# VectorE's wait for the late radial inputs, in the first or the eighth pass of the second layer

**Trace summary.** The page is one execution under the profiler, slowest core; times in us unless marked ns, Lnnn a source line. Parts: engine busy times, 40 slices in busy tenths (PEclk is TensorE's granted clock), DMA queues, the critical chain, the costliest instruction groups (busy, mean ns, idle before and its releaser), DMA issues. The chain is left out here.

```text
span 4716.6 us, 85042 instructions
## 1 busy us (share of the span) xinstructions
PE 3318.5 (70%) x19280; PEld 2225.1 (47%) x19408; DVE 2944.6 (62%) x10829; ACT 1866.4 (40%) x4263; POOL 3082.7 (65%) x3172
## 2 busy tenths in 40 slices
PE   6965556666666666666667487777777777778777
PEld 5823335555555555555555244344433444334445
DVE  8846667777777777777402266666666666666663
ACT  1331115555555555555787132222222222222222
POOL 3027777777777777777500377777777777777773
PEclk7576657887888777877886699999999999999998
DMA  8244446666666555555542422222222222222224
GB/s 287 101 171 157 148 154 228 216 214 221 227 224 215 184 191 192 186 180 189 175 142 72 78 58 58 57 58 58 58 58 58 58 58 58 58 58 58 58 58 107
DMA packets 329778, 611.97 MB, mean 130 GB/s; under 512 B 78099, under 2 KB 185923, under 8 KB 329731
## 3 DMA queue, kind: packets, MB, share of 16 engines
q1 hardware_dynamic: 229010, 399.20, 26.2%
q0 software_dynamic: 100720, 212.29, 15.1%
HBM read 393.11 MB, written 218.09 MB: 130 GB/s over the span
## 5 line engine op out<-in xcount | busy, mean ns | idle before, releaser
L580 POOL DMA_INDIRECT gmem<-xtab,gidx x1568 | 1517.8, 968 | 808.3 <-issue 745.7
L665 POOL DMA_INDIRECT slots<-msg,sidx x1564 | 1521.3, 973 | 643.2 <-issue 444.9
L830 ACT ACTIVATE gmem<-iota,arena 128x128 f32<-128x128 f32 x2000 | 621.4, 390 | 283.9 <-DMA arena<-slots 262.8
L1583 PE MATMUL bank<-arena,gmem 128*128 128x128 f32 x4000 | 661.1, 327 | 83.0 <-ACT gmem L835 80.8
L1147 DVE TENSOR_TENSOR coef_mem<-gmem,st_edge 128x384 f32<-128x384 f32 x392 | 222.4, 567 | 756.4 <-DMA gmem<-xtab,gidx 756.4
L1583 PEld LDWEIGHTS bank<-arena,gmem 128*128 128x128 f32 x4000 | 591.7, 232 | 102.7 <-ACT gmem L835 49.1
L1593 PE MATMUL bank<-coef_mem 128*128 128x128 f32 x3136 | 538.7, 327 | 73.5 <-DMA coef_mem<-ytab 62.6
L845 ACT COPY msg<-bank 128x512 f32<-128x512 f32 x392 | 227.1, 579 | 800.1 <-PE bank L1593 476.6
L1232 DVE TENSOR_REDUCE dupd<-rk 128x4 f32<-128x200 f32 x393 | 201.3, 512 | 533.0 <-DMA slots<-msg,sidx 519.6
L1593 PEld LDWEIGHTS bank<-coef_mem 128*128 128x128 f32 x3136 | 489.7, 238 | 81.2 <-issue 75.8
L1671 PE MATMUL bank<-coef_mem 128*32 128x256 f32 x3136 | 507.8, 403 | 0.0
(11 more groups left out here) (208 smaller groups left out, 5205.6 us busy)
## 6 DMA issues: line engine op xcount, KB each, us to landing
arena<-slots SPq DMA_DIRECT2D x250, 544.0 KB
arena<-tyb SPq DMA_DIRECT2D x99, 512.0 KB
arena<-dlb SPq DMA_DIRECT2D x99, 512.0 KB
slots<-zero SPq DMA_DIRECT2D x30, 1360.0 KB
coef_mem<-ytab SPq DMA_DIRECT2D x392, 64.0 KB
gmem<-xtab,gidx POOLq DMA_INDIRECT x1568
slots<-msg,sidx POOLq DMA_INDIRECT x1564
slots<-zero SPq DMA_DIRECT2D x1, 13328.0 KB, 38.5
```

The source lines that it names most:

```text
L580: pool.indirect_dma_start(gat[:, s % slots, i, :], None, tab, IX(ap=gidx[:, s % RING, i:i + 1], axis=0)).then_inc(got[k][s % slots], 16)
L665: pool.indirect_dma_start(slots, IX(ap=sidx[:, q % TPS, i:i + 1], axis=0), msg_out[:, q % TPS, i, :], None).then_inc(sent[q % TPS], 16)
L830: last = nc.scalar.activation(node_hot[:, g % 2, i, :], iota[:, :], ACT.Abs, bias=mbuf[:, k, j, P:P + 1])
L1583: last = T.matmul(bank[4 + k % 2][:, k // 2 * P:(k // 2 + 1) * P], node_hot[:, g % 2, i, :], mbuf[:, k, j, 0:P], start=(j == 0), stop=(j = ...
```

**Timings so far.**

- time, median of 3 runs: 4750.12 us
- the profiled execution, its own time: 4718.42 us
- its span: 4716.6 us
- granted TensorE clock, mean: 0.843
- busy: TensorE / VectorE / ScalarE / GpSimd: 70% / 62% / 40% / 65%
- gathers of the second layer (L580), first to last start: 2601.4 to 4644.7 us

**Reference program.**

```python
x = clip(r / R_MAX, 0, 1)                          # r = edge_weight, 200000
emb = exp(-0.5 * ((x[:, None] - centers) / sigma) ** 2) * NB ** 0.5 * (r <= R_MAX)[:, None]
h = silu(emb @ mlp_w0 + mlp_b0)
h = silu(h @ mlp_w1 + mlp_b1)
w = (h @ mlp_w2 + mlp_b2).reshape(-1, 4, MUL)      # MUL = 32
ss, vv = xs[senders], xv[senders]                  # the gathers
m0 = w[:, 0] * ss;  m1 = w[:, 1] * ss * Y1;  m2 = w[:, 2] * vv
m3 = w[:, 3] * (einsum('emc,ec->em', vv, Y1) / SQ3)
out = segment_sum(concat(m0..m3), receivers) @ W_out   # then the residual is added
```

**Change tried.** VectorE's loop over the 49 passes of the second layer becomes two loops over the same body: passes 0 to 6 and passes 7 to 48. The wait for `emb_ld2` leaves the body and stands between them. Pass j bounds block j + 1, so block 8 is bounded in pass 7. The other branch (`Else`) is unchanged.

```diff
                 dve.wait_ge(added["f1"][0], 16 * ADD_LEAD)
-                with dve.Fori(0, PASSES) as j:
+
+                def one_pass(j):
                     for q in range(RING):
                         if q == 2:
-                            dve.wait_ge(emb_ld2, 16 * (TPS * RING + 3))
                             bounded(j + 1)
                         hold(dve)
...
                         near_rows1(j, q + 1)
+                with dve.Fori(0, EARLY - 1) as j:
+                    one_pass(j)
+                dve.wait_ge(emb_ld2, 16 * (TPS * RING + 3))
+                with dve.Fori(EARLY - 1, PASSES) as j:
+                    one_pass(j)
```

**Outcome.** The kernel now needs 0.84% less time.

| | before | after |
|---|---|---|
| time, median (6 runs each, side by side) | 4754.91 us | 4714.82 us |
| ratio | | 0.9916, interval 0.9898 to 0.9933 |
| span of the profiled execution | 4716.6 us | 4705.6 us |
| VectorE's wait for the radial inputs | 51.8 us | none |
| GpSimd's longest pause within its gathers | 49.5 us | 5.7 us |

What follows compares the result with a forecast made beforehand. GpSimd's gather issue, about 5.0 us a step, was taken to set the pace through most of the second layer. The gain, 49 − 2.5 − 7, about 40 us, taken from 4750 us gave 4710 us, range 4700 to 4721.

Steps and rivals of the forecast that it cites:

- The ceiling of about 49 us: Second layer, first pass: GpSimd stands 49.5 us after issuing the gathers of steps 0 to 5; at most about 49 us go.
- The wait in the eighth pass is free: VectorE's wait for the radial inputs, moved to pass 7, comes some 280 us later and costs nothing.
- The charge for shared DMA engines, 2.5 us: In the formerly stalled stretch, gathers share DMA engines with the radial inputs; 2 to 3 us taken off the gain.
- the ring of four buffers: GpSimd's gather buffers: 12 us landing, 3 us products, 5 us issue turn in 20 us, no slower than GpSimd.
- The charge for the late write-back, 7 us: ScalarE's copy in step 11, due near 2677 us, awaits SyncE's first write-back, near 2694 us; 7 us charged.
- the lead of two steps: ScalarE's lead at its copy in step 11, said to hide part of the wait for the write-back; 7 us remain charged.
- The sum: Total gain over the kernel: 49 − 2.5 − 7, about 40 us, taking 4750 us to 4710 us.
- The way to the other side: Transfers delay gathers and write-backs, giving back all 49 us; second VectorE loop's code loading costs 10 us: 4760 us; slower, chance 0.02.

Runs made afterwards that it cites:

- second trace: The changed kernel run once more, unaltered, with its own runs of the kernel before: 4671.90 us, ratio 0.9908.

**Why the prediction held, and which of its terms were off.**

**The cause.** The kernel before let VectorE stop 51.8 us in the first pass for inputs that it needs only in the eighth. GpSimd, whose gathers set the pace of the layer, ran out of free buffers and paused 49.5 us, and at a full pace afterwards it could not make that up: from first to last start its gathers took 2043.3 us, 1993.8 without the pause, and in the changed kernel, in its second trace, 1998.5 us, 1994.5 without a pause of 4.0. With the wait moved, its longest pause is 5.7 us (4.0 us in a second trace). The time fell by 40.1 us, ratio 0.9916 (0.9898 to 0.9933), and in a second comparison the ratio was 0.9908 (0.9893 to 0.9923), which is 43 us (47.5 us at the medians). That this is the cause was shown from three sides. With the loop split but the wait kept in the first pass, the ratio to the kernel before was 1.0007. With the late transfers made tiny (4 KB each instead of about 164; this leaves out most of the late inputs), the kernel before reached 0.9894 and the changed kernel 0.9894: with nothing to wait for, the wait's place made no difference. With the wait put behind the first pass instead of the seventh, GpSimd paused 25.1 us and the ratio was 0.9953.

**The ceiling of about 49 us,** taken from GpSimd's pause and not from VectorE's 51.8 us, was the right quantity, though it comes from one trace: with the loop split and the wait kept, the pause was 44.7 us. In the kernel with the wait behind the first pass the pause also agrees with the time: 21.1 us more than in the changed kernel by the pauses, about 21 us by the ratios, with some 11 us either way (an estimate from the two intervals).

**The wait in the eighth pass is free:** right. The transfers were all issued by 2680.8 us and VectorE bounds block 8 at 2911.4 us; it met no wait for the inputs there in the trace after.

**The charge for shared DMA engines, 2.5 us** for gathers that land late beside the radial inputs: too high, and this is one of the two mis-sized terms. It took the 12 us from the last issue to the first use of step 0 as the landing time of every gather. The trace after gives from issue to landing, for the gathers from 2600 to 2680 us, and then for those from 2700 to 4600 us (least, median, most):

```profile
DMA to landing us min/median/max: 4.1/6.6/11.9
```

```profile
DMA to landing us min/median/max: 2.4/2.5/2.9
```

Twelve microseconds was the maximum. At 6.6 us the ring of four buffers turns in 6.6 + 3 + 5, about 15 us (an estimate with the prediction's 3 us of products and 5 us of issue), where GpSimd needs 20, and the experiment with tiny transfers leaves about 1 us to contention (1998.5 us of gathers less 4.04 of pause, against 1993.2 us). The gathers landed within 4.1 to 11.9 us while SyncE was issuing large transfers for 79.7 us, so they did not have to wait for that whole train. This agrees with the Trainium skill, page "DMA: Bandwidth & Descriptors", section "Queues, rings and completion order", which says that each DMA engine takes turns between its queues a packet at a time.

**The charge for the late write-back, 7 us** after the lead of two steps, because SyncE can write the first sums back only behind the transfers: the right mechanism in the right step, somewhat too high, and the second mis-sized term. SyncE was to end its issues near 2684 us and the write to land near 2694 us; SyncE ended at 2680.8 us and ScalarE went on at 2688.2 us. It cost GpSimd 5.7 us in one trace and 4.0 us in another. With the first write-backs put between the transfers, the pause was gone and the gathers took 4.2 us less; the time was 2.9 us lower at the medians, within the noise.

**The sum.** With the measured terms it reads 49.5 − 1 − 4 to 5.7, that is 43 to 44 us, where 40 was forecast; with the other trace's pause of 44.7 us it reads 38 to 40. The first comparison gave 40.1 us and the second 43 us by the ratio, and both intervals hold 40 as well as 44 us. That the first met the forecast within 0.1 us is luck: the pause, the two charges and the intervals are each uncertain by more than that. The 4714.8 us lie above the forecast of 4710 us because the kernel before took 4754.9 us in that comparison, not the 4750 us that the forecast started from.

**The way to the other side,** the whole 49 us given back by slower transfers and 10 us of code loading at the second loop, did not happen. No row stood behind the 10 us, and the split alone measured 1.0007 (0.9997 to 1.0016), at most 8 us; the transfers cost 5 to 7 us in all.

**What to carry to other kernels.**

Put a wait for a DMA in the iteration that first uses the data, by splitting the loop if need be; the split cost nothing measurable here (ratio 1.0007), and the wait in the first pass had cost some 40 to 44 us. The Trainium skill has the general form in "DMA: Bandwidth & Descriptors", section "Rules for kernel authors" (issue the DMA early, wait on its semaphore late), and the case bears it out. Price such a wait by the pause of the engine that sets the pace, in which what its buffers cover is already left out (49.5 us for VectorE's 51.8 with the wait in the first pass, 25.1 us for 30.0 with the wait behind it), and then ask what else is queued behind the same transfers: here the next limit was a write-back from the same issuing engine, 11.7 us late.

**What the runs showed of the hardware.**

The same gathers were issued at different rates in different traces. In the trace after, 155 or 156 were issued in 200 us, in all the others 157 to 159. One stretch of before, then of after (length, GpSimd's busy time and count, granted clock, DMA share, GB/s):

```profile
3500.00:3700.00 200.00, 151.88 (x158) 1.00 0.23 58
```

```profile
3500.00:3700.00 200.00, 153.08 (x155) 0.95 0.20 57
```

The gap is 33 us over the layer, almost the size of the effect, and the code does not explain it: the changed kernel showed 989 ns in one trace and 968 ns in another. Most of it lies in few gathers. Between 2700 and 4600 us, 103 of 1,469 took 1.2 us or more in the trace after (1.31 us on average, together some 36 us over the usual time), 3 in the trace before and 12 in the second trace of the changed kernel. The mean may go with the chip or the sitting and not with the single execution: four traces on one chip gave 967 to 968 ns, two on another 972 ns. The kernel before, too, took 4755 us in one comparison and 4719 us in the next, which fits the same difference, though its slower runs left no trace to show it. If so, it lengthened both kernels of the first comparison, and its ratio stands. What causes it stayed open. The Trainium skill, "Perfetto Trace Analysis", section "DMA Instruction — SWDGE (GPSIMD)", says that such a slice ends when the descriptors are written and not when the data have moved; this agrees with slices of 0.95 us whose data took 2.4 to 11.9 us to land. By that reading the longer slices are slower writing of descriptors and not slower transfers, which no run here tests.

How long SyncE is held by issuing went with the size of the transfers and with other traffic: the 32 large ones took 79.7 and 76.0 us to issue in the two traces where the gathers went on, 69.3 and 64.6 us in the two where they paused early, and 12.4 us when each brought 4 KB. Whatever stands behind them on the same engine, here the write-back, waits that long.
